# Third layer: four of eight similarity turns placed inside the experts' groups

## What was changed

Similarity turns 0 to 3 stay in their stage. Turns 4 to 7 run inside the experts' groups 1 to 4, spread over a group's chunks; their small products go into the right halves of banks 4 and 5. The experts' up products therefore rotate over two pairs of banks, no longer three. The experts' normalised tokens get a buffer of their own (`xn2`), and GpSimd takes over most of the statistics' moments and roots, group by group. In the experts' first group the second group's transposes, logits and gate transpose stand at chunks 4, 5 and 7 (before: 4, 4 and 6). Some scratch tensors move to other memory.

```diff
+        LEAD, LATE = 4, 1
+        OF_SIM = slice(S, 2 * S)
+        xn2 = vals[:, 4:8, :]
...
# TensorE
-                    for g in range(NG):
...
+                    for s in range(LEAD):
...
+                def within_experts(g, c):
+
+                    s, at = (g + LEAD - LATE, c) if g >= LATE else (NG, c)
+                    if s < NG and at == 0:
+                        similarities(s)
+                    if s < NG and at == 3:
+                        probability_transposes(s)
+                        weight_transposes(s)
+                    if s < NG and at == 4:
+                        attended(s)
+                        pooled(s)
+                    if s < NG and at == 6:
+                        outputs_attended(s)
+                        outputs_own(s)
+                    if c == NC2 - 1 and g + LEAD + 1 - LATE < NG:
+                        features(g + LEAD + 1 - LATE)
+
+                def behind_down(g, c):
+                    if g >= LATE and g + LEAD - LATE < NG and c == 0:
+                        maxima_transposes(g + LEAD - LATE)
...
                 def up(n):
                     g, c = divmod(n, NC2)
-                    if n > 2:
-                        pe.wait_ge(e.used, n - 2)
-                    elif n == 2:
-                        pe.wait_ge(m.o_read, NG)
+                    if n > 1:
+                        pe.wait_ge(e.used, n - 1)
                     for k in range(2):
-                        mm = nc.tensor.matmul(bank[2 * (n % 3) + k][:, :], w13[:, k, c * 128:(c + 1) * 128],
+                        mm = nc.tensor.matmul(bank[2 * (n % 2) + k][:, :], w13[:, k, c * 128:(c + 1) * 128],
...
                 for n in range(2, NC2 * NG):
                     g, c = divmod(n, NC2)
                     up(n)
-                    if g + 1 < NG and c == (4 if g == 0 else 0):
-                        features(g + 1)
...
+                    within_experts(g, c)
+                    if g + 1 < NG:
+                        if c == (4 if g == 0 else 1):
+                            features(g + 1)
+                        if c == (5 if g == 0 else 2):
                             logits(g + 1)
-                        if c == 6:
+                        if c == (7 if g == 0 else 6):
                             gate_transpose(g + 1)
                     if n >= LAG:
                         down(n - LAG)
...
+                    behind_down(g, c)
# ScalarE, in the experts' chunks
+                    if s < NG and at == 1:
+                        similarity_exponentials(s)
+                    if s < NG and at == 3:
+                        turned_probabilities(s)
+                    if c == NC2 - 1 and g + LEAD + 1 - LATE < NG:
+                        similar_features(g + LEAD + 1 - LATE)
# GpSimd
+                def norms(g):
+                    if g:
+                        pool.wait_ge(m.stats, g + 1)
+                        moments_and_roots(slice(TPG * g, TPG * g + TPG))
+                        pool.wait_ge(front_sems.xT, F2S["xT"] + g)
+                        if g > 1:
+                            pool.wait_ge(e.routed, g)
+                    else:
                         pool.wait_ge(stats_ready, 5)
...
+                similar(0)
+                similar(1)
+                pool.wait_ge(layer_done, 4)
+                moments_and_roots(slice(FIRST_SIMILAR, NT))
+                similar(2)
                 norms(0)
-                pool.wait_ge(m.hc, NG)
+                similar(3)
                 norms(1)
                 pool.wait_ge(keys_evac, 2 * H + 7)
+                for g in range(NG - 2):
+                    norms(g + 2)
+                    if g + 4 < NG:
+                        similar(g + 4)
+                    for b in (5 + 2 * g, 6 + 2 * g):
+                        if b < B - 1:
+                            keys(b)
                 pool.wait_ge(m.o_read, NG)
-                for g in range(2, NG):
...
# VectorE, first stage
-                    if g == 1:
-                        moments_of(rest)
...
+                    if s + 1 < LEAD:
+                        similarities(s + 1)
+                    if s == 1:
+                        for _ in range(3):
+                            better_root(first)
                         nc.vector.drain().then_inc(stats_ready, 1)
# VectorE, in the experts' chunks: part 0 stands ahead of a chunk's product, part 1 behind its gate
+                    if part == 0 and at == 0:
+                        similarities(s)
+                    if part == 1 and at == 0:
+                        peak_of_batch(s)
+                    if part == 0 and at == 2:
+                        normalised(s)
+                    if part == 1 and at == 2:
+                        weights_scaled(s)
+                    if part == 1 and at == 3:
+                        weights_evac(s)
+                    if part == 1 and at == 4:
+                        own_weights(s)
+                        product(s)
+                    if part == 1 and at == 6:
+                        output(s)
+                        statistics(s)
...
-                    if g and g + 1 < NG and c == 4:
+                    if g + 1 < NG and c == (5 if g == 0 else 4):
                         route(g + 1)
```

More of the change, by code:

```diff
@@ L1040, in similarity_steps, with features @@
             def similarity_steps():
-                def features(g):
-                    pe.wait_ge(m.xn, g + 1)
+                def features(s):
+                    pe.wait_ge(m.xn, s + 1)
+                    if s >= LEAD:
+                        pe.wait_ge(e.cT_evac, s - LEAD + LATE + 1)
+                    dst = bank[0 if s < LEAD else 7]
                     for j in range(TPG):
-                        mm = nc.tensor.transpose(bank[0][:, j * 128:(j + 1) * 128], xn[:, g % 2, j], ident[:, :])
+                        mm = nc.tensor.transpose(dst[:, j * 128:(j + 1) * 128], xn[:, s % 2, j], ident[:, :])
@@ L1060, in maxima_transposes, with sims, small_products, similarities @@
[L1060 to L1063, removed]
+                def sims(s):
+                    return bank[1][:, 0:S] if s < LEAD else bank[4][:, OF_SIM]
+                def small_products(s):
+                    return bank[6][:, 0:S] if s < LEAD else bank[4][:, OF_SIM]
+                def similarities(s):
+                    pe.wait_ge(m.xT_evac, s + 1)
+                    if s >= LEAD:
+                        pe.wait_ge(m.o_read, s)
+                    elif s:
+                        pe.wait_ge(m.sub, s)
+                    for j in range(TPG):
+                        place, at = 2 * (j % 2) + j // 2, (2 * s + j // 2) * T
+                        nc.tensor.matmul(sims(s)[:, place * T:(place + 1) * T], xnT[:, s % 2, j * 128:(j + 1) * 128],
+                                         g2[:, at:at + T], start=j == 0, stop=False)
+                    of_s = rb3[:, 2 * s * T:2 * (s + 1) * T].unsqueeze(1).broadcast_to([96, 2, 2 * T])
+                    nc.tensor.matmul(sims(s).rearrange("p (j c) -> p j c", j=2), onesb[0:96, :], of_s,
+                                     start=False, stop=True).then_inc(m.s, 1)
@@ L1064, in maxima_transposes @@
+                def maxima_transposes(s):
+                    if s >= LEAD:
+                        pe.wait_ge(m.sub, s + 1)
+                    else:
+                        pe.wait_ge(m.max, s + 1)
+                        if s:
+                            pe.wait_ge(m.hc_read, s)
                     for j in range(2):
-                        of_j = m1[:, TPG * g + 2 * j:TPG * g + 2 * j + 2]
-                        mm = nc.tensor.transpose(bank[6][0:2, j * 128:(j + 1) * 128], of_j, ident[:, :])
+                        of_j = m1[:, TPG * s + 2 * j:TPG * s + 2 * j + 2]
+                        mm = nc.tensor.transpose(small_products(s)[0:2, j * 128:(j + 1) * 128], of_j, ident[:, :])
@@ L1080, in pooled, with probability_transposes @@
                                                   start=j == 0, stop=j == 1)
                     mm.then_inc(m.hc, 1)
-                def probability_transposes(g):
-                    pe.wait_ge(m.normed, g + 1)
+                def probability_transposes(s):
+                    pe.wait_ge(m.normed, s + 1)
+                    dst = bank[2][:, 0:S] if s < LEAD else bank[5][:, OF_SIM]
                     for j in range(2):
-                        mm = nc.tensor.transpose(bank[2][:, j * 128:(j + 1) * 128],
+                        mm = nc.tensor.transpose(dst[:, j * 128:(j + 1) * 128],
@@ L1087, in probability_transposes, with attended @@
                                                  p4[:, 2 * j:2 * j + 2].rearrange("p k t -> p (k t)"), ident[:, :])
                     mm.then_inc(m.pT, 1)
-                def attended(g):
-                    pe.wait_ge(m.pT_evac, g + 1)
+                def attended(s):
+                    pe.wait_ge(m.pT_evac, s + 1)
+                    if s >= LEAD:
```

(179 more changed lines are left out.)

159 lines of the change are left out of this document (54 added, 105 removed).

## What the kernel has to compute

```python
# attention: hq = x normalised, hc = the context (64 rows per batch)
Sim = (hc @ w1)[:, :, None] + (hq @ w2)[:, None, :] + einsum('bid,bjd->bij', hc * w3, hq) + b_sim[0]
A = softmax(Sim, axis=2)
hq_hat = einsum('bij,bjd->bid', A, hq)
Batt = softmax(max(Sim, axis=2), axis=1)
hc_bar = einsum('bi,bid->bd', Batt, hc)[:, None, :]
out = concat([hc, hq_hat, hc * hq_hat, hc * hc_bar]) @ W_qv + b_qv
...
# experts
scores = sigmoid(xt @ gate_w.T)
_, idx = top_k(scores + gate_b, 4)
w = scores[idx] / sum(scores[idx]) * 2.5
for each expert e:
    y += comb[:, e] * (silu_and_mul(xt @ w13_e.T) @ w2_e.T)
y += silu_and_mul(xt @ w13_s.T) @ w2_s.T
# and so with the tokens in encoder_hc's place:
x = x + tanh(g_xattn[2]) * attention(layernorm(x), ctx)
x = x + tanh(g_ffn[2]) * experts(layernorm(x))
```

## Where the time went without the edit

| what | value |
|---|---|
| median of 3 runs | 1103.16 us (1100.97 to 1106.73) |
| the profiled execution's own time, its span | 1104.82 us, 1103.0 us |
| busy share over the span, PE / DVE / ACT / POOL | 90% / 68% / 46% / 39% |
| eight similarity turns, first logits of the experts | 500 us to 568 us |
| experts' up products (L1209), first and last | 570.9 us, 777.7 us |
| 500.5 to 510 us: PE busy, granted clock | 9.25 of 9.50 us, 0.64 |
| 527 to 535 us: PE busy, granted clock | 7.18 of 8.00 us, 0.71 |
| 535 to 544 us: PE busy, granted clock | 7.50 of 9.00 us, 0.71 |
| 597 to 777 us: PE busy, DVE, ACT, POOL, granted clock | 175.43, 104.58, 57.59, 30.18 of 180 us, 1.00 |
| waits of PE in 571 to 777 us | 5.9 us, 3.9 of them for the experts' residual (L2158) |

### One profiled run, no edit

The page is one execution under the profiler, slowest core; times in us unless marked ns, Lnnn a source line. Parts: engine busy times, 40 slices in busy tenths (PEclk is TensorE's granted clock), DMA queues, the critical chain, the costliest instruction groups (busy, mean ns, idle before and its releaser), DMA issues.

```text
span 1103.0 us, 17793 instructions
## 1 busy us (share of the span) xinstructions
PE 994.3 (90%) x6226; PEld 609.0 (55%) x6226; DVE 747.3 (68%) x2233; ACT 505.4 (46%) x1004; POOL 427.5 (39%) x659
## 2 busy tenths in 40 slices
PE   8999999997989989999899999999999995399990
PEld 6456666665444445347776565665555553177770
DVE  2657999998776667855675655555688887544347
ACT  2656667664344454642234333332354442256646
POOL 0072334444564254122350612000425765356662
PEclk7999999999999996997899999999999997699995
DMA  8069200000000021000006333333000111511128
GB/s 193 10 231 322 43 1 1 1 1 21 1 1 1 3 79 44 1 0 1 1 19 138 78 78 78 78 78 78 1 1 28 33 33 40 206 44 35 33 75 290
DMA packets 43976, 66.20 MB, mean 60 GB/s; under 512 B 6289, under 2 KB 26488, under 8 KB 43122
## 3 DMA queue, kind: packets, MB, share of 16 engines
q1 hardware_dynamic: 39282, 56.59, 18.7%
q0 software_dynamic: 4608, 8.50, 2.3%
HBM read 42.57 MB, written 23.55 MB: 60 GB/s over the span
## 4 chain that ended last, share of the span: by engine, by line
PE 69%; DVE 16%; ACT 5%; DMA 4%; issue 3%; POOL 1%; SPq 0%; DVEq 0%; POOLq 0%; ACTq 0%
PE bank L1209 8%; PE bank L1271 5%; PE bank L642 5%; PE bank L496 5%; PE bank L1225 5%; PE bank L539 5%; PE bank L440 3%; PE bank L1282 3%; PE bank L525 2%; PE bank L712 2%; PE bank L532 2%; PE bank L661 2%; DVE nmax L2301 2%; ACT att L1490 2%; DMA big_a<-gates 2%
## 5 line engine op out<-in xcount | busy, mean ns | idle before, releaser
L1209 PE MATMUL bank<-big_b 128*128 128x512 f32 x288 | 137.2, 601 | 0.0
L2301 DVE TENSOR_REDUCE nmax<-bank 128x16 f32<-128x1024 f32 x64 | 77.8, 1216 | 42.7 <-PE bank L648 29.7
L1695 ACT ACTIVATE att<-bank 128x512 f32<-128x512 f32 (+1 forms) x72 | 43.0, 597 | 137.9 <-PE bank L1209 137.5
L1827 POOL TENSOR_SCALAR xn<-xw,mean,rstd 128x128 f32<-128x128 f32 x62 | 49.3, 805 | 125.7 <-DVEq L2862 91.3
L1225 PEld LDWEIGHTS bank<-big_b,att 128*128 128x128 f32 (+1 forms) x576 | 73.3, 192 | 34.0 <-issue 18.9
L2798 DVE TENSOR_TENSOR att<-att,bank 128x512 f32<-128x512 f32 (+1 forms) x72 | 49.1, 683 | 58.2 <-PE bank L1225 55.4
L2050 POOL DMA_INDIRECT expert_outs<-big_a,big_b x70 | 68.1, 973 | 51.4 <-DVE big_a L2938 31.1
L1225 PE MATMUL bank<-big_b,att 128*128 128x128 f32 (+1 forms) x576 | 78.2, 278 | 5.2 <-DVE xw L2158 3.9
L2040 POOL DMA_INDIRECT expert_rows<-xw,big_b x64 | 63.7, 995 | 47.7 <-DVEq L2403 31.3
L1490 ACT ACTIVATE att<-bank 128x1024 f32<-128x1024 f32 x64 | 62.0, 1021 | 28.1 <-PE bank L688 28.1
L1271 PE MATMUL bank<-big_b 128*128 128x384 f32 (+2 forms) x192 | 72.8, 522 | 0.7 <-ACT big_b L1722 0.7
(11 more groups left out here) (450 smaller groups left out, 2212.5 us busy)
## 6 DMA issues: line engine op xcount, KB each, us to landing
big_a<-gates SPq DMA_DIRECT2D x14, 1024.0 KB, 10.3
expert_rows<-big_b SPq DMA_DIRECT2D x1, 5240.0 KB, 19.0
expert_outs<-big_b SPq DMA_DIRECT2D x1, 4096.0 KB, 31.5
big_a<-expert_outs SPq DMA_DIRECT2D x16, 256.0 KB, 6.5
big_a<-expert_rows SPq DMA_DIRECT2D x1, 2620.0 KB, 14.5
last_expert_outs<-big_b SPq DMA_DIRECT2D x1, 2048.0 KB, 34.2
big_a<-in_mask SPq DMA_DIRECT2D x2, 1024.0 KB, 13.9
big_b<-in_w_in SPq DMA_DIRECT2D x1, 2048.0 KB, 8.6
```

Of the source, the lines that this page charges most:

```text
L1209: mm = nc.tensor.matmul(bank[2 * (n % 3) + k][:, :], w13[:, k, c * 128:(c + 1) * 128], xnT_all[:, g * GW:(g + 1) * GW], start=True, stop=True)
L1827: ins = nc.gpsimd.tensor_scalar(xn[:, b % 2, j], x[:, t], mean[:, t:t + 1], rstd[:, t:t + 1], SUB, MUL)
L2301: nc.vector.tensor_reduce(nmax[:, j], psum[:, 2048:3072].rearrange("p (h t) -> p h t", t=T), AX.X, MAX, negate=True).then_inc(s.free, 1)
```

## Measured

Slower: a run takes 0.54% more time than it did.

The changed kernel took 1109.06 us in the median of 37 runs (1105.19 to 1117.3), the kernel before, run beside it, 1103.49 us in as many. The ratio is 1.0054, with a 95% interval of 1.004 to 1.0069: about 6 us slower. The time lies in the range of the prediction, but the predicted "no change" is wrong: the interval excludes it. The profiled execution of the change took 1107.43 us, with a span of 1105.6 us.

A forecast was written before the change was run, and what follows sets the result against it. The prediction took TensorE to bound the kernel where the change acts. Its terms, 9.2 - 4 - 3 - 2, summed to near zero, so it forecast 1103 us, 8 times in 10 between 1095 and 1111.

The forecast's parts named there:

- no change: Whole kernel: gains and new waits nearly cancel, predicted 1103 us; chance of ending within 0.5% 0.44.
- What can come back is only idle time and low clock: Similarity stage: four turns free 34.9 us but need 25.7 us of TensorE work in full expert groups; 9.2 us return.
- TensorE waits twice for GpSimd: Fourth group's transposes wait about 4 us for GpSimd's normalisations; the experts' first group waits 3 us at the ninth chunk.
- Two bank pairs, table loads and a busier VectorE: Experts: two bank pairs instead of three, ScalarE's extra table loads and busier VectorE cost 1 to 3 us more.
- the ring of two pairs: Experts: a chunk's product held behind routing and similarity work stalls TensorE once or twice a group, 1112 us.

## Afterwards

### Why the prediction missed

The forecast for moving four of the eight turns of the similarity attention into the experts' groups was "no change, 1103 us"; the kernel became slower, 1.0054 of the time before (1.004 to 1.0069), 1109.06 us. The main cause is that GpSimd, in its fixed order, normalised a group for the experts ahead of the similarity group that TensorE needed first. With nothing but these two orders exchanged the changed kernel fell from 1110.39 to 1097.37 us on one chip: TensorE's waits for GpSimd, with what follows them, cost 13.0 us. That is more than the moved turns bring: without the waits the kernel is 6.2 us faster than the kernel before on that chip, 11.3 us on another.

- *What can come back is only idle time and low clock, 9.2 us.* Borne out. I reckoned that four turns leave the stage with 34.9 us and come back as 25.7 us of TensorE work. With the waits gone, the stretch from the last residual of the layer before to the experts' last one was 10.2 us shorter than in the kernel before in one trace and 8.5 us in another. A turn inside a group cost 6.6 us (groups 32.52 us apart against 25.91) where I had 6.4.
- *TensorE waits twice for GpSimd: 4 us in the third turn, 3 us in the ninth chunk of the experts' first group.* Both happened, at the places named, for the reasons named: TensorE was idle for 3.0 us at 526.8 us and for 4.1 us at 571 us, each time behind a pair of normalisations of 3.1 to 3.7 us. **This is the step that failed, by its size: it stood at 7 us in the sum and cost 13.0 us in the timed runs, 13.6 and 15.2 us in two pairs of traces.** Exchanging the order in the first stage shortened the stretch by 6.3 us, exchanging it in the experts by 7.5 us, both by 13.6 us.
- Three things were missing from that term. The first wait left low clock behind it: the granted clock over 530 to 545 us was 0.75 with the wait and 0.95 without it, the rest of the third turn took 1.5 us longer and the fourth turn 1.4 us (10.0 against 8.6). The second did the same on a smaller scale: 5 us for 4.1 us of waiting, with up products behind it at 2.78 us instead of 1.88. And the order that I had read as an event of the experts' first group stands in a loop: three more groups each waited 0.55 us and took 33.29 instead of 32.52 us, 2.3 us together.
- *Two bank pairs, table loads and a busier VectorE cost 1 to 3 us.* Small, and not resolved. A group without a turn took 25.9 us with three pairs and with two, and the up products waited 1.1 us for VectorE in the whole kernel, while the down products waited 2.7 us less for the residual. With all eight turns back in their stage and everything else of the change kept, the time was 1.0009 of the time before (0.9982 to 1.0036): between 2 us less and 4 us more. The table loads were not tried by themselves.
- *The strongest way to a slower end was the ring of two pairs, 1112 us.* The time came near that number by another road.

In sum: 9.2 - 4 - 3 - 2 = 0 should have read 10.2 - 13.6 = -3.4 in the first traces of these kernels. On the chip that ran the changed kernel, the one with both orders exchanged and the kernel before side by side, the timed runs have 6.2 - 13.0 = -6.8. The first traces show less because the traced execution of the change took 1.6 us less than its median and that of the kernel before 1.3 us more. A second traced execution of the changed kernel had a clock of 0.61 over 530 to 545 us where the first had 0.75, and a stretch 3.3 us longer.

An instruction of GpSimd that waits holds all that stand behind it: the similarity norm needed nothing of the routing, and stood behind an idle of 16.04 us. With the two exchanged it ran more than 20 us earlier. The Trainium skill, in "TensorE: Matmul & The Clock Gate" (Architectural detail), says the same: each of GpSimd's cores works its queue in strict order. The trace agrees with that.

On the clock: in the three traces of the changed kernel and its variants that have the first wait, TensorE was busy 11.8 of the 15 us from 515 to 530 us, and the clock of the next 15 us was 0.75, 0.74 and 0.61. In the four traces of its variants without that wait TensorE was busy 14.7 us, and the clock behind was 0.95, 1.00, 0.86 and 0.96. The Trainium skill, in "TensorE: Matmul & The Clock Gate" (What's actually happening), says that the chip sets the clock by how busy TensorE has been of late. These seven windows agree, but others show it less plainly. In the kernel before, TensorE was busy 14.2 us over the same window, and the clock behind was 0.77. With all eight turns back in their stage the clock fell from 0.96 to 0.68 behind 15 us in which TensorE was busy 13.9 us, and stayed at 0.67 behind 14.3 us. Why is open.

### What to carry to other kernels

Before work is woven into another stage, write down, for every helper engine, its list in order and for each entry the time at which it can start and the time at which it is wanted. An entry that waits for something late must not stand ahead of one that is ready and wanted sooner; here exchanging two pairs of steps was worth 13 us, more than the 6 to 11 us that moving the turns brought.

A wait of the engine that bounds the kernel costs more than its own length where a lower clock follows (6.3 us for 3.0, and 5 us for 4.1, in the traces here), and one inside a loop counts once a round. When a stage is full (25.6 of 25.9 us busy), work moved into it returns only the gaps and the clock of where it came from; subtract its busy time first.

### What was not expected of the hardware

A wait of 3.0 us of TensorE in a stage that already ran at a clock of 0.6 to 0.75 took 6.3 us off the end when it was removed; the part beyond the wait lies about equally in the rest of the same turn and in the turn behind it, where the clock was low. The clock itself also differed between executions of one kernel: 0.75 and 0.61 over the same 15 us of the changed kernel.

GpSimd's normalisation of a tile of 128 x 128, 0.8 us in the median, took up to 1.3 us inside the experts (four of them 3.72 us at 564.15, against 3.12 us for the four at 567.86). What it shared with whom then was not tried.
